# Loads in another order, an iteration's restart moved, and more places for a product's operand in a two-layer kernel

### What is the reference?

```python
x = L0_attn_x
xn = _layernorm(x)
x = x + _L0_attn_ref(xn, ...) + _L0_ffn_ref(xn, ...)
xn = _layernorm(x)
x = x + _L1_attn_ref(xn, ...) + _L1_ffn_ref(xn, ...)

# _L0_attn_ref: one head of 128
qkv = einsum('bsc,cf->bsf', x, Wqkv) + bqkv
attn = softmax(q @ k.T * scale)
return (attn @ v) @ Wo + bo

# _L0_ffn_ref: 4x4 matrices, one for each token
def sinkhorn_log(logits, num_iters=50, tau=0.1):
    Z = logits / tau
    ...
    def step(carry, _):
        u, v = carry
        u = -logsumexp(Z + v[..., None, :], axis=-1)
        v = -logsumexp(Z + u[..., :, None], axis=-2)
        return ((u, v), None)
    ...
    return exp(Z + u[..., :, None] + v[..., None, :])
H_res = (1 - g) * I + g * sinkhorn_log(H_res_logits)
x_pre = einsum('btnc,btn->btc', x_streams, H_pre)
x_mixed = einsum('btij,btjc->btic', H_res, x_streams)
return x_mixed + einsum('btc,btn->btnc', x_pre @ W_branch, H_post)

# _L1_ffn_ref: w holds the gates of 8 experts of rank 16
main = xf @ weight.T
tmp = einsum('ni,eir->enr', xf, lora_A) * w.T[:, :, None]
out = main + einsum('enr,ero->no', tmp, lora_B) * ALPHA
```

### Which lines change?

- Loads: the first 1 MB of `x` becomes two transfers of 512 KB with a semaphore each, so that the statistics of tiles 0 and 1 wait for the first alone. `w_qkv` leaves ScalarE's queue for SyncE's, behind the second megabyte of `x`; its high part is made after the high parts of tiles 0 to 3.
- Attention's bias `bo`: GpSimd adds it to tiles 0 to 7 instead of 0 to 4 in the projections' stage; the three matmuls that added it to tiles 5 to 7 in the mixing stage are gone.
- Restart: the two logarithms, the two additions to `Z` and the exponential go to the end of the projections' stage, before and after `take_vT(3)` and before `take_v(3)`. In the mixing stage the half steps start at once; the maxima of tiles 0 and 1 and the weights stand between half steps, and the later work is placed against `FIRST_MAX` 11 instead of 7.
- Low rank: four places for the high parts and four for the low parts of `tw`; the waits for TensorE's products of the block before the last go.

```diff
...
         w_in, const, bq_ok = sem("a_w_in"), sem("a_const"), sem("a_bq")
+        x_first, wqkv_in = sem("a_x_first"), sem("a_wqkv_in")
         st_done, mv_done, var_eps, rstd_ok, xn_ok = sem("a_st"), sem("a_mv"), sem("a_var"), sem("a_rstd"), sem("a_xn")
...
         v_mm, v_ok, lg_mm, lg_ok = sem("a_vmm"), sem("a_v"), sem("a_lgmm"), sem("a_lg")
-        head_done, k_ok = sem("a_head"), sem("a_k")
+        head_done, k_ok, logs_ok, z_ok = sem("a_head"), sem("a_k"), sem("a_logs"), sem("a_z")
         scaled, summed, factor_ok = ([sem(f"a_{n}{i}") for i in range(PARTS)] for n in ("scaled", "summed", "factor"))
         TQ = 4
-        W_LOADS = 3
+        W_LOADS = 2
         HEAD = 5
...
         def _(sp):
-            for n in range(4):
-                sp.dma_start(x1[:, TQ * n:TQ * n + TQ, :],
-                             a["x"][512 * n:512 * n + 512, :]
-                             .rearrange("(t p) c -> p t c", p=P)).then_inc(x_in[n], 16)
+            def x_load(t, tiles, ok):
+                sp.dma_start(x1[:, t:t + tiles, :], a["x"][P * t:P * (t + tiles), :].rearrange("(t p) c -> p t c", p=P)).then_inc(ok, 16)
+
+            x_load(0, 2, x_first)
+            x_load(2, 2, x_in[0])
+            x_load(TQ, TQ, x_in[1])
+            sp.dma_start(wqkv, a["w_qkv"]).then_inc(wqkv_in, 16)
+            x_load(2 * TQ, TQ, x_in[2])
+            x_load(3 * TQ, TQ, x_in[3])
             sp.wait_ge(w_in, 16 * W_LOADS)
+            sp.wait_ge(wqkv_in, 16)
             for dst, src in ((m.gw1_s, a["w_gate1"]), (m.la_s, a["w_lora_a"]), (m.lb_s, a["w_lora_b"]),
...
             rms_of(0)
-            add_bo(2)
+            for t in (2, 3, 4):
+                add_bo(t)
             rstd_of(2)
-            add_bo(3)
-            add_bo(4)
+            for t in (5, 6, 7):
+                add_bo(t)
             pool.wait_ge(k_ok, 1)
...
             def stats(n):
-                dve.wait_ge(x_in[n], 16)
                 for t in range(TQ * n, TQ * n + TQ):
+                    if t == 0:
+                        dve.wait_ge(x_first, 16)
+                    elif t == (TQ * n if n else 2):
+                        dve.wait_ge(x_in[n], 16)
                     stat(t)
...
             assert not between
+            dve.wait_ge(logs_ok, 2)
+            after(dve.tensor_tensor(Z[:], Z[:], wide_rows(m.sk_lrow[:]), ALU.add))
+            dve.tensor_tensor(Z[:], Z[:], wide_cols(m.sk_lcol[:]), ALU.add).then_inc(z_ok, 1)
 
...
             act.dma_start(wlog[:], a["w_log"]).then_inc(w_in, 16)
-            act.dma_start(wqkv, a["w_qkv"]).then_inc(w_in, 16)
             act.dma_start(small[:], a["small0"]).then_inc(w_in, 16)
...
             act.activation(wlogT_h[:], wlog[:], ACT.Copy).then_inc(wl_hi, 1)
-            act.activation(wqkv2_h[:], wqkv, ACT.Copy).then_inc(wq_hi, 1)
 
...
             high_xT(0, 1, 2, 3)
+            act.wait_ge(wqkv_in, 16)
+            act.activation(wqkv2_h[:], wqkv, ACT.Copy).then_inc(wq_hi, 1)
             take_lg(0)
...
             take_k(3)
+            for k in range(PARTS):
+                act.wait_ge(factor_ok[k], 1 + EARLY_HALVES)
+            act.activation(m.sk_lrow[:], m.sk_row[:], ACT.Ln).then_inc(logs_ok, 1)
+            act.activation(m.sk_lcol[:], m.sk_col[:], ACT.Ln).then_inc(logs_ok, 1)
             take_vT(3)
+            act.wait_ge(z_ok, 1)
+            act.activation(K[:], Z[:], ACT.Exp)
             take_v(3)
...
         wbr, wo0 = turned("wbr", [P, D]), turned("wo0", [P, HID])
-        bo = sb("bo0", [1, HID])
         nmax, rsum, rinv = sb("nmax0", [P, NT]), sb("rsum0", [P, NT]), sb("rinv0", [P, NT])
...
         scaled, summed, factor_ok = ([sem(f"b_{n}{i}") for i in range(PARTS)] for n in ("scaled", "summed", "factor"))
-        k_ok, factors, logs_ok, z_ok, mix_ok = sem("b_k"), sem("b_factors"), sem("b_logs"), sem("b_z"), sem("b_mix")
+        mix_ok = sem("b_mix")
         xp_ok, xp_mm, xpT_ok, y_mm, y_ok = (sem("b_" + n) for n in ("xp", "xpmm", "xpT", "ymm", "y"))
...
         stat, mv, veps, rstd, mhalf = m.stat[0], m.mv[0], m.veps[0], m.rstd[0], m.mhalf[0]
-        RW_MAX, RW_DONE, GATE, LATER_HEAD = 2, 6, 9, 14
+        RW_MAX, RW_DONE, GATE, LATER_HEAD = 2, 5, 8, 13
 
...
 
-        FIRST_MAX, PER_UNIT, HALVES = 7, 20, 2 * SINKHORN_ITERS - EARLY_HALVES
+        FIRST_MAX, PER_UNIT, HALVES = 11, 20, 2 * SINKHORN_ITERS - EARLY_HALVES
         BY_ACT, SHARE_SLOTS = range(TB - 3, TB), 8
...
             sp.dma_start(wo0[:], a["w_out0"]).then_inc(w_in, 16)
-            sp.dma_start(bo[:], a["small0"][0:1, 3 + NLOG:SMALL0]).then_inc(w_in, 16)
             sp.wait_ge(m.copied, 16 * m.COPIES)
...
             pool.memset(mhalf, -0.5).then_inc(half_ok, 1)
-            pool.wait_ge(k_ok, 1)
             with pool.Fori(0, HALVES // 2) as it:
...
 
-            between = {0: [(weights, 0)], 1: [(maximum, 2)], 3: [(maximum, 3)], 4: [(gates, 0)], 5: [(later_head, 0)],
-                       6: [(invert, t) for t in range(UQ)]}
+            between = {1: [(maximum, 0), (weights, 0)], 2: [(maximum, 1)], 4: [(maximum, 2)], 6: [(maximum, 3)], 7: [(gates, 0)],
+                       8: [(later_head, 0)], 9: [(invert, t) for t in range(UQ)]}
             for t in range(UQ, NT):
...
             for t in range(NT - UQ):
-                between.setdefault(FIRST_MAX + PER_UNIT * (t // UQ + 1) + ((1, 1, 3, 4) if t < NT - 2 * UQ else (-3, -3, -1, 0))[t % UQ], []).append((add_heads, t))
-
-            weights_max(0)
-            dve.wait_ge(logs_ok, 2)
-            after(dve.tensor_tensor(Z[:], Z[:], wide_rows(lrow[:]), ALU.add))
-            dve.tensor_tensor(Z[:], Z[:], wide_cols(lcol[:]), ALU.add).then_inc(z_ok, 1)
+                between.setdefault(FIRST_MAX + PER_UNIT * (t // UQ + 1) + ((1, 1, 3, 4) if t < NT - 2 * UQ else (-4, -4, -3, -2))[t % UQ], []).append((add_heads, t))
+
             for k in range(PARTS):
                 dve.memset(part_of(col, k), 1.0).then_inc(factor_ok[k], 1)
-            maximum(0)
-            maximum(1)
+            weights_max(0)
             for half in range(HALVES):
...
         def _(act):
-            act.activation(lrow[:], row[:], ACT.Ln).then_inc(logs_ok, 1)
-            act.activation(lcol[:], col[:], ACT.Ln).then_inc(logs_ok, 1)
-            act.wait_ge(z_ok, 1)
-            act.activation(K[:], Z[:], ACT.Exp).then_inc(k_ok, 1)
             act.wait_ge(chain, RW_MAX)
...
                             if unit == 1:
-                                pe.wait_ge(w_in, 48)
+                                pe.wait_ge(w_in, 32)
                             if unit < UNITS:
...
                     pe.wait_ge(part_ok, NS * (e + 1))
-                    if j == 0:
-                        pe.matmul(bank[2 + n][:], m.ones[0:1, :], bo[:], start=True, stop=False)
-                    pe.matmul(bank[2 + n][:], m.ident[:], slots[:, e % SHARE_SLOTS, :, :].rearrange("p i d -> p (i d)"), start=False,
+                    pe.matmul(bank[2 + n][:], m.ident[:], slots[:, e % SHARE_SLOTS, :, :].rearrange("p i d -> p (i d)"), start=j == 0,
                               stop=j == NS).then_inc(part_mm, 1)
...
         small = sb("small1", [P, SMALL1])
-        tw_h = [at(f"tw_h{i}_", 182 + 2 * i, [P, 512], F32R) for i in range(2)]
+        tw_h = [at(f"tw_h{i}_", kb, [P, 512], F32R) for i, kb in enumerate((182, 184, 178, 180))]
         tw = [x[:, 512 * k:512 * k + 512] for x in (tmpT_first, tmpT) for k in range(2)]
...
         hT = sb("hT", [GH, 512])
-        tw_l = [at("tw_l_even", hT_at, [P, 512], F32R), at("tw_l_odd", h_at, [P, 512], F32R)]
+        tw_l = [at(f"tw_l{i}_", kb, [P, 512], F32R) for i, kb in enumerate((hT_at, h_at, 190, 192))]
         pick = m.pick[:, b]
...
             def low_rank_low(n):
-                if n >= 2:
-                    dve.wait_ge(main_mm, place_of["lora", TQ * (n - 2) + TQ - 1] + 1)
                 dve.wait_ge(tw_hi, n + 1)
-                dve.tensor_tensor(tw_l[n % 2][:], tw[n], f32(tw_h[n % 2][:]), ALU.subtract).then_inc(tw_lo, 1)
+                dve.tensor_tensor(tw_l[n][:], tw[n], f32(tw_h[n][:]), ALU.subtract).then_inc(tw_lo, 1)
 
...
                 if n >= 2:
-                    act.wait_ge(main_mm, place_of["lora", TQ * (n - 2) + TQ - 1] + 1)
-                act.activation(tw_h[n % 2][:], tw[n], ACT.Copy).then_inc(tw_hi, 1)
+                    act.wait_ge(tw_lo, n - 1)
+                act.activation(tw_h[n][:], tw[n], ACT.Copy).then_inc(tw_hi, 1)
 
...
                         pe.wait_ge(p_in[2], 32)
-                    last = mm3(pe, bank[MAIN_BANKS[p % 2]][:], [(tw_h[n % 2][:, cols], tw_l[n % 2][:, cols], lb_h[:], lb_l[:])], start=kind == "lora")
+                    last = mm3(pe, bank[MAIN_BANKS[p % 2]][:], [(tw_h[n][:, cols], tw_l[n][:, cols], lb_h[:], lb_l[:])], start=kind == "lora")
                 last.then_inc(main_mm, 1)
```

### What does the profiler show before the change?

One profiled execution on the slowest core, in us unless ns is written; L12 is line 12 of the kernel. 1 busy time (PEld: TensorE's weight loads), 2 busy tenths in 40 slices (PEclk: granted clock), 3 DMA queues, 4 the chain that ended last, 5 costly groups with the idle time before them and its releaser, 6 DMA issues. The chain is left out here.

```text
span 2266.9 us, 34679 instructions
## 1 busy us (share of the span) xinstructions
PE 2193.0 (97%) x11190; PEld 1808.7 (80%) x11190; DVE 1543.7 (68%) x3818; ACT 1068.3 (47%) x2282; POOL 1015.1 (45%) x1122
## 2 busy tenths in 40 slices
PE   6898999999999999999998989999999999999998
PEld 5554778888888888888886867888888888888887
DVE  6789666777777777757575575666666666666565
ACT  2466334454545454545453333545454544454454
POOL 5341715353536362848683103444434343435341
PEclk9999999999999999999998999999999999999999
DMA  9600681010111101020202372010101010101000
GB/s 352 224 1 19 240 323 55 29 46 29 45 37 37 40 35 56 19 67 25 68 12 83 131 309 93 10 65 9 65 9 65 9 65 10 64 26 48 28 33 33
DMA packets 70072, 165.26 MB, mean 73 GB/s; under 512 B 4721, under 2 KB 38897, under 8 KB 63346
## 3 DMA queue, kind: packets, MB, share of 16 engines
q1 hardware_dynamic: 69554, 162.95, 20.3%
q10 hardware_dynamic: 432, 1.32, 0.1%
HBM read 113.40 MB, written 72.61 MB: 82 GB/s over the span
## 5 line engine op out<-in xcount | busy, mean ns | idle before, releaser
L1932 DVE TENSOR_TENSOR pT<-psum,pT 128x512 fp32r<-128x512 f32 x576 | 387.4, 688 | 254.1 <-ACT pT L1980 251.8
L1980 ACT ACTIVATE pT<-psum 128x512 fp32r<-128x512 f32 x576 | 330.7, 596 | 312.9 <-PE psum L2041 312.8
L1815 POOL TENSOR_TENSOR probs_even<-probs_even,rinv 128x1024 f32<-128x1024 f32 (+2 forms) x192 | 240.7, 1254 | 519.6 <-DVE rinv L1923 519.6
L1918 DVE CUSTOM_DVE_ANT_0 psum<-psum,causal 128x256 f32<-128x256 f32 (+7 forms) x512 | 386.0, 767 | 33.0 <-PE psum L98 29.0
L1971 ACT ACTIVATE probs_even<-psum,nmax 128x1024 f32<-128x1024 f32 (+3 forms) x256 | 204.2, 798 | 242.2 <-DVE nmax L1918 238.5
L1815 POOL TENSOR_TENSOR probs_odd<-probs_odd,rinv 128x896 f32<-128x896 f32 (+2 forms) x192 | 198.8, 1043 | 258.4 <-DVE rinv L1923 258.4
L96 PE MATMUL psum<-keys,q 128*128 128x512 f32 (+3 forms) x768 | 265.7, 346 | 3.9 <-DVE q L1862 2.8
L2066 PE MATMUL psum<-wo,oT 128*128 128x512 f32 x1024 | 267.7, 404 | 1.4 <-ACT oT L1984 1.4
L98 PE MATMUL psum<-keys,q 128*128 128x512 f32 (+3 forms) x768 | 262.2, 341 | 0.0
L97 PE MATMUL psum<-keys,q 128*128 128x512 f32 (+3 forms) x768 | 262.0, 341 | 0.0
L2053 PE MATMUL psum<-pT,vals 128*128 128x512 f32 x576 | 250.3, 434 | 0.0
(11 more groups left out here) (309 smaller groups left out, 4202.0 us busy)
## 6 DMA issues: line engine op xcount, KB each, us to landing
wq<-wq_copy SPq DMA_DIRECT2D x16, 1024.0 KB, 4.8
k_parts<-kv_out SPq DMA_DIRECT2D x32, 512.0 KB, 3.5
v_parts<-kv_out SPq DMA_DIRECT2D x32, 512.0 KB, 3.5
wo<-wo_copy SPq DMA_DIRECT2D x16, 1024.0 KB, 4.8
keys<-k_parts SPq DMA_DIRECT2D x32, 512.0 KB, 4.3
vals<-v_parts SPq DMA_DIRECT2D x64, 256.0 KB, 3.4
acc<-in_x SPq DMA_DIRECT2D x4, 1024.0 KB, 11.9
xn_later<-xn SPq DMA_DIRECT2D x1, 2048.0 KB, 15.9
```

The source lines that it names most:

```text
L1815: pool.tensor_tensor(p, p, rinv[:, u, h:h + 1].to_broadcast([P, (TB - u) * P]), ALU.mult).then_inc(p_ok, 1)
L1918: dve.tensor_tensor_reduce(out=row, in0=row, in1=causal[:, S - n:S], scale=-1.0, scalar=-2 * MASKED, op0=ALU.add, op1=ALU.min, accum_out=n ...
L1932: dve.tensor_tensor(pT[:, n % PT_SLOTS, 1, :], bank[T_BANK + n % 2], f32(pT[:, n % PT_SLOTS, 0, :]), ALU.subtract).then_inc(t_lo, 1)
L1980: act.activation(pT[:, n % PT_SLOTS, 0, :], bank[T_BANK + n % 2], ACT.Copy).then_inc(t_hi, 1)
```

### How long did it take before?

| | before |
|---|---|
| time, median of 3 | 2273.39 us (2267.96 to 2275.63) |
| profiled execution | 2268.7 us, span 2266.9 us |
| PE busy | 2193.0 us (97%) |
| DVE busy | 1543.7 us (68%) |
| ACT busy | 1068.3 us (47%) |
| POOL busy | 1015.1 us (45%) |
| TensorE clock granted, mean | 0.993 |

### What happened to the run time?

The edit hardly moved the run time (-0.37%).

| | before | after |
|---|---|---|
| time, median of 10 | 2273.41 us (2267.96 to 2276.11) | 2264.98 us (2261.54 to 2269.49) |
| ratio after / before | | 0.9963, 95% interval 0.9952 to 0.9975 |
| profiled execution | 2268.7 us, span 2266.9 us | 2266.86 us, span 2265.1 us |

The change made the kernel 8.4 us faster in the medians. The two profiled executions differ by only 1.8 us: that of before is among its fastest runs, that of after is slower than its median.

What follows compares the result with a forecast made beforehand. TensorE, busy 97% of the span, was taken as the bound, with VectorE also ending the mixing stage; -2.2 - 4.0 + 0.9 - 1.9 = -7.2 us gave 2266.2 us, range 2260 to 2271.

Steps and rivals of the forecast that it cites:

- the head: Start of kernel, before TensorE's first transpose: first four tiles' statistics end 2 to 2.5 us sooner, TensorE starts as much sooner: -2.2 us.
- the mixing stage: Layer 0's mixing: half steps fill VectorE's gaps, gaining 4 us; TensorE loses three bias products, 3.4 us: -4.0 us.
- the low-rank sums: Low-rank operand: with four places the high part is ready early, the low part's VectorE time stays: -1.9 us.
- The stage's boundary: End of projections: the exponential's 1.28 us table load stands before the last v copy, partly hidden by a transpose: +0.9 us.
- The rival to be feared: Maxima's fixed places come later than their scores, holding TensorE some 3 us each, table loads exposed: about 2281 us; slower 0.04.

### Why the forecast held, and where its steps missed

The forecast was 2266.2 us, in a range of 2260 to 2271; the measured time was 2264.98 us, 8.4 us below before where 7.2 us were forecast. The total came out nearly right, and in part by luck: the start of the kernel (the head) was forecast to give 2.2 us and gives 0.1, and this was made up by some 2.7 us that go with TensorE's clock or with chance. The steps on the mixing stage, its boundary and the low-rank sums were right in mechanism and nearly in size.

**The main cause.** At an equal granted clock the kernel before lies 5.7 us above the changed one (standard error 0.6 us), and two stages make up nearly all of it. In the low-rank sums TensorE no longer waits 2.17 us for an addition. In layer 0's mixing stage TensorE and VectorE both have less to do, which takes 3.5 us off the stage, less 0.8 us at its start. The kernels with one edit changed agree. With two places put back for the low-rank operand the changed kernel's level at an equal clock rose by 3.1 us, and with four places alone that of the kernel before fell by 2.2 us. With the restart (the logarithms, the additions to Z and the exponential) put back into the mixing stage the changed kernel's level rose by 2.2 us, and with the three bias matmuls put back by 2.5 us (standard errors 0.6 to 0.8 us).

**The low-rank sums (forecast -1.9 us; measured -2.07 us).** ScalarE could make the last high part only when TensorE was through with the block before the last, VectorE's low part and an addition stood behind it, and TensorE waited 2.17 us for that addition. With four places alone, and full clock in both executions, the stretch fell from 39.66 to 37.59 us. The forecast rightly left the first wait of 1.82 us, which is VectorE's queue of work and is there after the change too.

**What goes with the clock.** In the medians this edit looks larger: four places alone took the kernel before from 2272.6 to 2267.7 us, and two places put back took the changed kernel from 2265.0 to 2271.8 us. Less than half of either step is left at an equal clock. The 46 runs of kernels with four places had a mean clock of 0.9932, the 71 runs with two places 0.9919 (standard errors 0.0002 each); at 1.32 us for each 0.001 that is 1.8 us. That the places cause it is not shown. Two sets of runs of the same kernel before had 0.9917 and 0.9929. The traces show no better clock in the low-rank stretch either: 1.00, 0.92 and 0.92 with two places, and 0.91, 0.96, 0.92, 1.00 and 0.96 with four. With the clock down to 0.91 or 0.92 the stretch took 41.33 and 42.44 us with two places and 40.15 and 40.33 us with four, so the edit is worth 1 to 2.3 us there too, and hardly more than at full clock.

**The head (forecast -2.2 us; about -0.1 us left).** The step assumed that the first four tiles' statistics end 2 to 2.5 us earlier; they ended 1.6 us earlier. The first half of the megabyte did land at 5.28 us, but the second half held tiles 2 and 3 until 7.34 us, only 0.41 us before the old landing at 7.75 us, and TensorE started 1.25 us earlier, at 11.38 us. The step also took this lead as kept. It was lost 20 us later: GpSimd's additions of the bias, now three instead of two at that point, ran beside VectorE's five operations on Z. Three of these took 1.16, 0.95 and 0.83 us. Before, only one was as long (0.96 us), and the five took 2.37 us from start to end instead of 3.74 us. With the three additions moved behind the half steps they took 0.23, 0.29 and 0.29 us, and 1.0 us of lead was kept at tile 8, although the matmuls ahead of them ran slower in that execution. By the Trainium skill, SBUF — State Buffer, in the section "SBUF: two separate sides", VectorE and GpSimd share one pair of ports as an exclusive lock that is held for the whole instruction, for VectorE operations in a 2-port mode, or with two SBUF inputs against a GpSimd operation that reads SBUF. The trace agrees: the scaling that takes 0.23 us alone starts 0.21 us after a GpSimd addition of 1.27 us and ends only 0.10 us after that addition does. The two reductions among the five took 0.29 and 0.38 us with and without the additions beside them.

**The mixing stage (forecast -4.0 us; measured -3.5 us).** The stage fell from 140.26 to 136.73 us at a clock of 0.98 both times, with two stretches at the lower clock in either. The forecast said that VectorE and TensorE end it together, so that both must be shortened. Four combinations show this, once the clock is taken out. A stretch at the lower clock in which TensorE works costs 1.6 us: the kernel before took 140.26 us with two of them and, with only the low-rank places changed, 137.03 us with none. The other three entries at full clock are estimates from that cost:

| mixing stage | bias by three matmuls | bias by GpSimd, earlier |
|---|---|---|
| restart in the stage | 140.3 us with two stretches; 137.0 us with none | 138.2 us with one; about 136.6 us with none |
| restart before the stage | 141.8 us with three; about 137.0 us with none | 136.7 us with two; about 133.5 us with none |

At full clock, taking the matmuls away alone gives some 0.5 us, moving the restart alone nothing, and both 3.5 us. With the matmuls alone gone, VectorE ends the stage, and TensorE waits 7.59 us for it at the end instead of 4.23 us. The restart's own share in the changed kernel is therefore some 3.0 us here, from 136.6 to about 133.5 us. Not all that VectorE won early is left: the half steps' last scaling came at 174.63 us instead of 182.27 us, and behind it VectorE had 42.93 us of work instead of 40.09 us and 4.35 us of idle time instead of 2.24 us.

**The stage's boundary (forecast +0.9 us; measured +0.76 us).** From the last transpose of v to the first scores 2.35 us passed instead of 1.59 us: the exponential's table load of 1.28 us stands ahead of the last copy of v and is hidden by the transpose in part. With this the restart's move nets some 2.3 us; with it undone the level at an equal clock rose by 2.2 us (standard error 0.8 us). The Trainium skill, ScalarE: Activation LUTs, "What ACT_TABLE_LOAD costs", has some 1.28 us for the load of a set; the trace agrees. The drain of some 1.38 us that the same sentence adds is not in this trace: the load ended at 84.07 us and the exponential started at 84.08 us.

**The sum.** By the traces the parts are -0.1, +0.76, -3.5 and -2.1 us, -4.9 us in all; 117 runs compared at an equal clock give 5.7 us between before and after, and a mean clock higher by 0.0012 adds 1.6 us. The remaining 1 us to the 8.4 us of the medians is within the interval of the ratio (5.7 to 10.9 us). The rival to be feared, maxima that come too late after their scores at the new places, did not occur: the fourth maximum had waited 2.31 us for scores and waits no longer, and TensorE's waits for the exponentials in the stage fell from 3.4 to 2.4 us.

### What carries over to other kernels?

Where two engines end a stage together, cost a change by the four combinations: each half alone may give little or nothing, and here some 0.5 and 0 us became 3.5 us. Before the four are compared, look where in the stage the clock was down: two executions at 0.98 were not alike, by an estimated 1.6 us, because in one of them half of the slow time fell where TensorE had nothing to do. Follow an earlier start to the next place where the old chain is met, and look at what the change has put beside it; a lead of 1.25 us was given back to additions that ran on GpSimd "for free". When a gain is below half a per cent, set spans against the granted clock of many runs before a trace is read, since one pair of traces showed 1.8 us where the medians showed 8.4. And run the unchanged kernel twice: here its two sets of runs differed in mean clock as much as the kernels that were compared.

### What did the runs show of the hardware?

- The 117 runs had mean granted clocks from 0.988 to 0.997, and the spans of one kernel's runs followed: 1.32 us for each 0.001. At the lower of the two levels (1.2 instead of 2.4 GHz) a matmul of 512 columns took 0.63 us instead of 0.39 us.
- The same mixing stage took 140.26 us at a clock of 0.98 and 137.03 us at 1.00.
- Back-to-back GpSimd additions stretched VectorE operations of 0.23 to 0.29 us to 0.83 to 1.16 us, among them a plain scaling with one tensor input (1.16 us). Reductions beside the same additions kept their 0.29 and 0.38 us.
